# Writing the last group's second attention out by itself, in halves and in the first attention's buffers

**Profiler page.** The page is one execution under the profiler, slowest core; times in us unless marked ns, Lnnn a source line. Parts: engine busy times, 40 slices in busy tenths (PEclk is TensorE's granted clock), DMA queues, the critical chain, the costliest instruction groups (busy, mean ns, idle before and its releaser), DMA issues.

```text
span 583.6 us, 15065 instructions
## 1 busy us (share of the span) xinstructions
PE 544.2 (93%) x3792; PEld 452.0 (77%) x3825; DVE 447.8 (77%) x1652; ACT 418.4 (72%) x1102; POOL 232.1 (40%) x449
## 2 busy tenths in 40 slices
PE   6678999999999999999999999999977999999993
PEld 5556678777787878778777787767756799999993
DVE  3766979889898898988989888776555377777777
ACT  1355667878878788787887878877643578888883
POOL 6222214442434424334243342331322036666665
PEclk8999999999999999999999999999999799999998
DMA  8504325052250522505235051230320377777732
GB/s 202 121 14 151 95 69 165 6 160 83 82 163 1 162 79 84 159 4 162 71 91 163 0 163 35 76 110 9 102 72 2 120 223 242 247 236 218 221 119 72
DMA packets 78834, 66.46 MB, mean 114 GB/s; under 512 B 9916, under 2 KB 64460, under 8 KB 78796
## 3 DMA queue, kind: packets, MB, share of 16 engines
q1 hardware_dynamic: 65562, 60.60, 34.0%
q10 hardware_dynamic: 13234, 5.42, 3.4%
HBM read 61.57 MB, written 4.42 MB: 113 GB/s over the span
## 4 chain that ended last, share of the span: by engine, by line
PE 78%; issue 6%; DVE 5%; POOL 5%; ACT 4%; ACTq 1%; DVEq 0%; POOLq 0%
PE bank L1496 14%; PE bank L1483 13%; PE wide L206 5%; PE bank L1728 5%; PE bank L1738 4%; PE wide L1728 4%; PE wide L239 4%; PE wide L1738 4%; PE bank L1475 3%; PE bank L1476 3%; PE bank L1477 3%; PE wide L231 2%; PE wide L199 2%; PE wide L1524 2%; PE wide L220 2%
## 5 line engine op out<-in xcount | busy, mean ns | idle before, releaser
L1496 PE MATMUL bank<-w,h2w 128*128 128x128 f32 x768 | 104.2, 279 | 1.8 <-DVE h2w L1080 1.8
L1496 PEld LDWEIGHTS bank<-w,h2w 128*128 128x128 f32 x768 | 94.8, 192 | 6.9 <-DVE h2w L1080 3.0
L1483 PE MATMUL bank<-h,w 128*128 128x512 f32 x192 | 98.8, 596 | 0.3 <-ACT h L821 0.3
L816 ACT ACTIVATE h<-bank,b 128x512 f32<-128x512 f32 x96 | 66.3, 690 | 41.7 <-PE bank L1483 41.5
L821 ACT ACTIVATE h<-bank,b 128x512 f32<-128x512 f32 x96 | 66.0, 688 | 12.9 <-PE bank L1477 12.7
L1080 DVE TENSOR_TENSOR h2w<-h,wide_w 128x512 f32<-128x512 f32 x96 | 64.8, 676 | 8.2 <-ACT h L816 8.0
L1475 PE MATMUL bank<-xnTh,w1h 128*128 128x512 f32 x96 | 66.9, 697 | 0.0
L100 POOL TENSOR_TENSOR route_var_eps<-route_mean_var,eps 128x4 f32<-128x4 f32 x16 | 10.4, 651 | 115.2 <-DVE route_mean_var L93 115.1
L100 POOL TENSOR_TENSOR at_var_eps<-at_mean_var,eps 128x4 f32<-128x4 f32 x32 | 12.9, 403 | 94.0 <-DVE at_mean_var L93 94.0
L268 ACT ACTIVATE at_pr<-at_lk,at_nm 128x128 f32<-128x128 f32 x128 | 41.3, 414 | 3.6 <-DVE at_nm L303 3.6
L206 PE MATMUL wide<-at_wc,at_xT 128*128 128x130 f32 x256 | 36.0, 286 | 5.1 <-ACT at_xT L247 5.1
(11 more groups left out here) (264 smaller groups left out, 1364.0 us busy)
## 6 DMA issues: line engine op xcount, KB each, us to landing
wide_w<-w_scratch SPq DMA_DIRECT2D x96, 256.0 KB, 4.5
mask<-in_L_ffn_W SPq DMA_DIRECT2D x124, 128.0 KB, 2.4
x<-in_x SPq DMA_DIRECT2D x16, 256.0 KB, 5.1
adj_in<-in_adj SPq DMA_DIRECT2D x16, 256.0 KB, 5.8
wide_w<-bmix_scratch SPq DMA_DIRECT2D x16, 256.0 KB, 3.6
xin<-in_x SPq DMA_DIRECT2D x15, 256.0 KB, 5.6
out<-at_pr ACTq DMA_DIRECT2D x8, 256.0 KB, 3.1
out<-at_prT ACTq DMA_DIRECT2D x7, 256.0 KB, 2.8
```

Of the source, the lines that this page charges most:

```text
L816: a.activation(h2[:, e % 2, :], b_h2[:, :], ACT.Relu, bias=b2[:, e:e + 1]).then_inc(h2_ready, 1)
L1483: pe.matmul(b_h2[:, :], w2[:, e, :], h1[:, e % 2, :], start=True, stop=True).then_inc(l2_done, 1)
L1496: last = pe.matmul(b_out[:, s], h2w[:, e % 2, s], w3[:, e, :], start=False, stop=(e == E0 - 1), skip_group_check=True)
```

**Starting point.**

| | us |
|---|---|
| median of 3 runs | 587.17 (584.67 to 588.05) |
| the profiled execution | 585.35, span 583.6 |
| TensorE busy, of the span | 544.2 (93%) |
| VectorE, ScalarE, GpSimd busy | 447.8 (77%), 418.4 (72%), 232.1 (40%) |
| TensorE busy from 320 to 340 | 19.93 of 20.00 |
| TensorE busy from 425 to 430, 430 to 435, 435 to 440 | 3.28, 3.21, 3.02 of 5.00 each |

**Computes.**

```python
x = x + gat0(layernorm(x), adj)      # Wh = h W; e_ij = leaky_relu(f_i + f_j), masked by adj
                                     # softmax over j, alpha @ Wh, elu
x = x + moe0(layernorm(x))           # router, 6 experts of three layers, top 2 by softmax, per node
x = x + gat1(layernorm(x), adj)      # the same form as gat0, other weights
x = x + moe1(layernorm(x))           # logits = mean over the nodes of a graph @ Wr + br;
                                     # softmax, scale by load (summed over all graphs), softmax,
                                     # top 2 of 8 experts per graph; y = gelu(x W1) W2; layer norm of the sum
```

**Change tried.** Rounds 16 and 17 of TensorE, ScalarE and VectorE are replaced by one function per engine, late_attention. It runs the second attention of group 15 in at0's SBUF tiles (whose own work has ended) and in PSUM banks that are idle by then: the transposed input in b_h2, the scores and the transposed probabilities in b_h2 and b_out, the projections and sums in b_at0 and b_misc. From the projection's scaling on, VectorE and ScalarE work on two graphs at a time. The last expert matmuls stand ahead of group 14's transposes of probabilities, and the input's measuring ahead of group 14's y. Group 14's pooled sums, like group 15's, are now made by TensorE from x, rstd and the shift; the normalized copies and transposes of both come behind the sums. GpSimd's drain follows: its split is that of at0, and the norm of group 15's pooling uses the router's buffers (rn).

```diff
+    late_xT = b_h2
+    late_z = [b_h2[:, lane[0]], b_out[:, lane[1]]]
+    late_parts = [b_at0[:, 0:2 * STRIDE].rearrange("p (t c) -> p t c", t=2),
+                  b_misc[:, 0:2 * STRIDE].rearrange("p (t c) -> p t c", t=2)]
...
                 if i0 == N:
-                    attn_pool_split(at1, p, zero, N - 1)
+                    attn_pool_split(at0, p, zero, N)
                 if live("attn1", i0, -1) and not last(i0):
                     attn_pool_negative(at1, p, x, const_ready, i - 2)
                 if live("attn1", i0) and i0 != N:
                     attn_pool_split(at1, p, zero, i - 1)
-                if live("pool", i0):
+                if last(i0):
+                    norm_root(rn, p, eps, minus_half, N, rn["xn_ready"])
+                    p.wait_ge(rn["rstd_ready"], N + 1)
+                    p.tensor_tensor(rn["shift0"][:, :], rn["mv"][:, :, 0], rn["rstd"][:, :], ALU.mult)\
+                        .then_inc(rn["shift_step"], 1)
+                    p.wait_ge(rn["shift_step"], 1)
+                    p.tensor_tensor(rn["shift"][:, :], rn["shift0"][:, :], minus_one[:, :], ALU.mult)\
+                        .then_inc(rn["shift_step"], 1)
+                    p.tensor_copy(rstd3[:, (N - 1) * GG:N * GG], rn["rstd"][:, :])
+                elif live("pool", i0):
                     g = i - 2
                     norm_root(pn, p, eps, minus_half, g, pn["xn_ready"])
                     norm_shift(pn, p, minus_one, g)
...
+            def late_attention():
+
+                attn_act_prT(at1, a, N - 2)
+                a.wait_ge(at0["xT_done"], N + 1)
+                a.activation(at0["xT"][:, :], late_xT, ACT.Copy).then_inc(at0["xT_ready"], 1)
+                attn_act_elu(at1, a, N - 2)
+                a.wait_ge(at0["rows_done"], N + 1)
+                a.activation(at0["rows"][:, :], b_out.bitcast(BF16)[:, 0:P], ACT.Copy).then_inc(at0["rows_ready"], 1)
+                for q in range(2):
+                    a.wait_ge(at0["z_done"], N + 1 + q)
+                    need(a, at0["x_ready"], N)
+                    a.activation(at0["lk"][:, lane[q]], late_z[q], ACT.Copy).then_inc(at0["z_ready"], 1)
+                for q in range(2):
+                    a.wait_ge(at0["lk_ready"], N + 1 + q)
+                    a.wait_ge(at0["nm_ready"], N + 1 + q)
+                    for t in range(2 * q, 2 * q + 2):
+                        c = slice(t * P, (t + 1) * P)
+                        last_t = a.activation(at0["pr"][:, c], at0["lk"][:, c], ACT.Exp, bias=at0["nm"][:, t:t + 1])
+                    last_t.then_inc(at0["pr_ready"], 1)
+                for q in range(2):
+                    a.wait_ge(at0["prT_done"], N + 1 + q)
+                    a.activation(at0["prT"][:, lane[q]], late_z[q], ACT.Copy).then_inc(at0["prT_ready"], 1)
+                for q in range(2):
+                    a.wait_ge(at0["y_ready"], N + 1 + q)
+                    a.activation(at0["lk"][:, lane[q]], at0["y"][:, lane[q]], ACT.Exp).then_inc(at0["yexp_ready"], 1)
+                    a.wait_ge(at0["yexp_ready"], N + 1 + q)
+                    a.activation(at0["lk"][:, lane[q]], at0["lk"][:, lane[q]], ACT.Relu, bias=1.0, scale=-1.0)\
+                        .then_inc(at0["yneg_ready"], 1)
+
             def body(i, i0):
+                if i0 == N:
+                    late_attention()
...
 
-            a.wait_ge(msum_done, 1)
-            a.activation(msum[:, NG - GG:NG], b_pool[:, 0:GG], ACT.Copy).then_inc(msum_ready, 1)
+            a.wait_ge(msum_done, 2)
+            a.activation(msum[:, NG - 2 * GG:NG], b_pool[:, 0:2 * GG], ACT.Copy).then_inc(msum_ready, 1)
             a.wait_ge(head_dve, 2)
             a.activation(hd[:, 3, :], hd[:, 0, :], ACT.Exp, bias=hd[:, 2, 0:1]).then_inc(head_act, 1)
+            a.wait_ge(p_xnT_done, N - 1)
+            a.activation(xnT3[:, cols(N - 2)], late_xT, ACT.Copy).then_inc(xnT3_ready, 1)
             a.wait_ge(p_xnT_done, N)
...
 
+            def late_attention():
+
+                v.wait_ge(l3_done, N * E0)
+                v.wait_ge(at1["x_ready"], N - 2)
+                v.tensor_tensor(xe[:, 1 - N % 2, :], b_out[:, :], x[:, cols(N - 1)], ALU.add).then_inc(x_experts_ready, 1)
+                measure(at1["norm"], N - 1, x_experts_ready, N, lambda t: xe[:, 1 - N % 2, t * P:(t + 1) * P])
+                attn_dve_y(at1, v, N - 2)
+                v.wait_ge(at0["wh_done"], N + 1)
+                v.wait_ge(at1["norm"]["rstd_ready"], N)
+                for q in range(2):
+                    t2 = slice(2 * q, 2 * q + 2)
+                    half = v.tensor_tensor(at0["wh"][:, t2, 1:P + 3], late_parts[q][:, :, 0:WIDE],
+                                           at1["norm"]["rstd"][:, t2].unsqueeze(2).broadcast_to([P, 2, WIDE]), ALU.mult)
+                half.then_inc(at0["wh_ready"], 1)
+                attn_dve_positive(at1, v, xe[:, N % 2, :], const_ready, N - 2)
+                for q in range(2):
+                    t2 = slice(2 * q, 2 * q + 2)
+                    v.wait_ge(at0["z_ready"], N + 1 + q)
+                    v.scalar_tensor_tensor(at0["lk"][:, lane[q]], at0["lk"][:, lane[q]], SLOPE, at0["lk"][:, lane[q]],
+                                           ALU.mult, ALU.max).then_inc(at0["lk_ready"], 1)
+                    v.wait_ge(at0["lk_ready"], N + 1 + q)
+                    v.tensor_reduce(at0["nm"][:, t2], tiles(at0["lk"][:, :])[:, t2, :], AX, ALU.max, negate=True)\
+                        .then_inc(at0["nm_ready"], 1)
+                measure(pn, N - 2, at1["x_ready"], N - 1)
+                for q in range(2):
+                    t2 = slice(2 * q, 2 * q + 2)
+                    v.wait_ge(at0["agg_done"], N + 1 + q)
+                    v.reciprocal(at0["rsum"][:, t2], late_parts[q][:, :, 0]).then_inc(at0["rsum_ready"], 1)
+                    v.wait_ge(at0["rsum_ready"], N + 1 + q)
+                    v.tensor_tensor(tiles(at0["y"][:, :])[:, t2, :], late_parts[q][:, :, 1:P + 1],
+                                    at0["rsum"][:, t2].unsqueeze(2).broadcast_to([P, 2, P]), ALU.mult)\
+                        .then_inc(at0["y_ready"], 1)
+                for q in range(2):
+                    v.wait_ge(at0["y_ready"], N + 1 + q)
+                    v.scalar_tensor_tensor(at0["prT"][:, lane[q]], at0["y"][:, lane[q]], 0.0, xe[:, 1 - N % 2, lane[q]],
+                                           ALU.max, ALU.add).then_inc(at0["elu_ready"], 1)
+                for q in range(2):
+                    xh = slice((N - 1) * GW + 2 * q * P, (N - 1) * GW + 2 * (q + 1) * P)
+                    v.wait_ge(at0["elu_ready"], N + 1 + q)
+                    v.wait_ge(at0["yneg_ready"], N + 1 + q)
+                    v.tensor_tensor(x[:, xh], at0["prT"][:, lane[q]], at0["lk"][:, lane[q]], ALU.subtract)\
+                        .then_inc(at0["x_ready"], 1)
+                measure(rn, N, at0["x_ready"], N + 2, x_tile(N - 1))
+                v.wait_ge(r_xnT_done, N)
+                norm_apply(pn, v, buf_tile(r_xn), x_tile(N - 2), N - 2)
+                v.wait_ge(p_xnT_done, N - 2)
+                norm_apply(rn, v, buf_tile(p_xn), x_tile(N - 1), N)
+
             def body(i, i0):
+                if i0 == N:
+                    late_attention()
+                if i0 >= N:
...
 
-            def busy_drain(i0, count):
-                if i0 >= N:
-                    busy(b_h1, count)
-
...
 
+            def late_attention():
+
+                layer3(N * E0 - 1, E0 - 1)
+                attn_pe_transpose_probs(at1, pe, ident, N - 2)
+                pe.wait_ge(x_experts_ready, N)
+                pe.wait_ge(at0["y_ready"], N)
+                for t in range(GG):
+                    last_t = pe.transpose(late_xT[:, t * P:(t + 1) * P], xe[:, 1 - N % 2, t * P:(t + 1) * P], ident[:, :])
+                last_t.then_inc(at0["xT_done"], 1)
+                attn_pe_aggregate(at1, pe, N - 2)
+                pe.wait_ge(at0["xT_ready"], N + 1)
+                pe.wait_ge(wrow_ready, N)
+                for t in range(GG):
+                    last_t = pe.matmul(late_parts[t // 2][:, t % 2, 0:WIDE], at0["xT"][:, t * P:(t + 1) * P],
+                                       at1["wc"][:, :], start=True, stop=True, skip_group_check=True)
+                last_t.then_inc(at0["wh_done"], 1)
+                busy(b_h1, 10)
+                pe.wait_ge(at0["split_step"], 4 * N + 4)
+                pe.transpose(b_out.bitcast(BF16)[:, 0:P], at0["src"][:, :], identb[:, :]).then_inc(at0["rows_done"], 1)
+                busy(b_h1, 2)
+                pe.wait_ge(at0["rows_ready"], N + 1)
+                for q in range(2):
+                    pe.matmul(late_z[q], identb[:, :], mask[:, (N - 1) * GW + 2 * q * P:(N - 1) * GW + 2 * (q + 1) * P],
+                              start=True, stop=False, skip_group_check=True)
+                    pe.matmul(late_z[q], at0["rows"][:, :], spread[:, 0, 2 * q:2 * q + 2, :].rearrange("p t d -> p (t d)"),
```

(97 more changed lines are left out.)

**Forecast.** No engine is full: one chain of short dependent steps bounds the drain, TensorE the last layer behind it. Savings of 2.1, 1.3 and 1.6 us make 5.0 at x, less 0.3, about 4.6 at the logits: 582.6 us, range 579.8 to 585.8.

**After the run.** New time over old: 0.9877, so faster.

The changed kernel took 580.21 us (median of 6 runs, 579.75 to 581.19) beside 587.49 us of the kernel before (584.67 to 590.44): a ratio of 0.9877, 95% interval 0.9847 to 0.9907. In a second comparison it was 580.81 beside 586.92 us, 0.9902 (0.988 to 0.9923). The gain is 6 to 7 us, where 4.6 us were forecast.

A forecast was written before the change was run, and what follows sets the result against it.

The forecast's parts named there:

- The start of the drain: Last expert matmuls to scaled projections: reordering about 1.0 us, free bank 1.6, transposes of xe 2.6 earlier, 2.1 left.
- The loss of 0.5 us: At the scaled projections: 2.6 us shrinks to 2.1, as group 14's sums precede the projection and GpSimd's root comes last.
- The halves: Softmax to x: no wait for group 14's measuring, overlapping halves, fewer steps before the sums; about 1.3 plus 1.6 us.
- The sum at x: At group 15's x, the savings along the chain make 5.0 us.
- The end: From x on: group 14's transposes give back 0.3 us, logits about 4.6 earlier, head and last layer follow unchanged.
- The clock: TensorE in the drain: fewer fillers may bring the clock's fall earlier, stretching pooled sums and transposes 1 to 2 us; uncounted.
- The way to no gain at all: Clock falls already in the softmax, twenty filling matmuls at half speed hold the pooled sums back, chain gains nothing: 587.5 us.

**Why the prediction was right in direction and nearly in size.**

The forecast was 582.6 us, 4.6 less than before, in a range of 579.8 to 585.8; 580.21 and 580.81 us were measured, both in the range's lower part. The main cause is the one forecast: the drain is a single chain of dependent steps, and the change shortened it. Counted from the last multiplication by the gates, the indices of the experts came after 24.17 us instead of 29.10, 4.9 us earlier, and the last matmul after 142.75 instead of 148.17 (means of two traces each), 5.4 us earlier.

**The start of the drain.** Forecast was 1.0 us by the last expert matmuls' place ahead of the transposes, 1.6 by the free bank in place of the wait for group 14's y, 2.6 together at the transposes of group 15's input (xe), of which 2.1 would be left at the scaled projections, because GpSimd's reciprocal root would come last there. The traces show 0.85 us by the order, 1.51 by the wait, 2.36 at the transposes and 2.39 at the scaled projections. The loss of 0.5 us did not come: VectorE did wait for the root last, for 0.36 us, but the root itself was ready 2.47 us earlier, above all because xe came earlier and its variance is measured ahead of y now. With the old order and a wait for y put back, the free bank kept, the scaled projections came 2.17 us later and the kernel took 584.1 us; no run put the shared bank back alone. The wait that went is one that sharing a PSUM bank asks for: the Trainium skill, in PSUM — Partial Sum Buffer, section "PSUM bank collisions raise a hardware error", gives the rule to guard PSUM with semaphores by bank and quadrant, or simply by bank, and not by address. The traces agree as far as they go, with 0.77 us of idle TensorE behind y in the shared bank and 0.35 us behind xe alone in the free one; no run here shows a collision.

**The halves.** The forecast put about 1.3 us of saving on the softmax and 1.6 on the steps from there to x. It came to 0.85 and 1.78 us (lead of 2.39 at the projections, 3.24 at the exponentials, 5.02 at x). The sizes were near, but the split of causes was off: the 1.6 us counted a transposition and seven filling matmuls removed ahead of the sums, beside the overlap of halves. With the last group taken whole but at full clock, x came 2.61 us later than with the halves and, from the copied rows to x, only 0.40 us sooner than before (9.94 against 10.34). Not all of these 2.6 us are new: the kernel before already took this group's y, elu and x in halves, and from the end of the sums to x it needed 2.85 us, the whole form 3.06 and the changed kernel 2.20. So the halves that the change added carry some 2.4 us, and all that was moved out of the way on this stretch some 0.6.

**The sum at x.** The forecast's 5.0 us were measured as 5.02, but by luck: its three terms of 2.1, 1.3 and 1.6 us came to 2.39, 0.85 and 1.78, and the errors cancel.

**The end.** The forecast let group 14's transposes ahead of the logits give back 0.3 us. They gave back almost nothing: the lead was 5.02 us at x and 5.00 at the logits. This is the mis-sized term by which 4.6 instead of 5.0 us were forecast there (5.0 less 0.3 is 4.7). The head and the last layer were forecast unchanged. The head kept a lead of 4.93 us at the indices, but another 0.5 us went between the last layer's first and last matmul (117.4 to 116.9 us, means). All of it lies in that layer's first sixteen matmuls, here in the kernel before and in the changed one:

```profile
456.74 3.53 PE L1728 MATMUL bank<-xnT,mask 128*128 128x128 f32 x16 [0.33 <-ACT mask L999]
```

```profile
453.04 3.10 PE L1835 MATMUL bank<-xnT,mask 128*128 128x128 f32 x16 [0.32 <-ACT mask L1039]
```

In the second traces they took 3.37 and 2.77 us, and 2.05 us where the granted clock was 1.00; behind them the layer took 113.9 us in all four. TensorE's half clock, which began in the head, reached less far into the last layer with the change: 0.53 over 458 to 460 us before, where the layer began at 456.74, and 0.68 over 454 to 456 now, where it began at 453.04.

**The clock.** The forecast named an earlier fall of TensorE's clock as the danger, 1 to 2 us on the pooled sums and transposes, and took no term for it. It put the fall of the kernel before down to a thinner stretch ahead of it, but TensorE was busy for 2.29 us of the four before 452, hardly thinner than the 3.02 of five from 435 to 440, where the clock stayed at 1.00. In one of the two traces of the changed kernel the granted clock did fall, to 0.50 over 442 to 444 us, in the other it was 1.00; the indices came after 24.17 and 24.18 us. The fall was free because the twenty filling matmuls, 4.01 us in it against 2.34 without, ended about when the last reciprocal root was ready. So this step missed where it put the cost, and was right to leave it out of the sum. The way to no gain at all that the forecast described, with the clock falling around the softmax, came nearest in the change without its halves: it gained nothing (587.85 us), and it took 582.0 us when more filling matmuls kept the clock at 1.00 in the trace. Its own trace had the fall, but there the fillers held the pooled sums back by 0.2 us only (0.9 with the old order put back), and the last matmul came 2.2 us later than in the changed kernel; where its typical execution lost the rest, no trace shows. The Trainium skill, in TensorE: Matmul & The Clock Gate, section "What's actually happening", states that "the default state is throttled, and activity releases the throttle"; the traces agree, with 1.00 and 0.50 of full speed (2.4 and 1.2 GHz) as the two levels, and idle stretches ahead of the falls.

**What stays open.** The medians of the kernel before and the changed one differ by 7.3 and 6.1 us, the traces by 5.4 to the last matmul. The second interval (0.988 to 0.9923, 4.5 to 7.0 us) holds 5.4, the first (5.5 to 9.0) just misses it. Ahead of the drain, where nothing was changed, the last multiplication ended anywhere between 425.6 and 429.2 us in eight traces, so a us or two can hide there; what the longer first comparison consists of was not found.

**What to carry to other kernels.**

Where the tail of a pipeline is one chain of small steps on several engines, a bank of its own for the next step and an order by who is waited for are worth about as much as splitting the work in halves: some 2.2 and 2.4 us here, and in the traces they add up. Count such steps from an event that both traces share, not from the start of the span. And look at TensorE's granted clock before judging a variant of a thin stretch: without more filling matmuls, the form that takes the last group whole seemed to cost 7.6 us, with them 1.2 to 1.8, and 2.1 in the traces.

**What the runs showed of the hardware that was not expected.**

Half clock can outlast the idle stretch that began it. With the old order put back, in the one execution traced, TensorE was busy for 2.00 of every 2 us from 456 on and still had 0.50 until 468; in the kernel before, the fall of 452 was over by 460. The last layer took 121.56 us with the long fall, 117.3 to 117.5 in the kernel before, and 116.0 and 116.5 in the two executions without one. What decides its length was not tried.

A tiny GpSimd instruction takes nearly thrice as long beside some VectorE instructions. The timeline of the kernel before:

```profile
437.70 0.66 DVE L299 SCALAR_TENSOR_TENSOR at_lk<-at_lk 128x512 f32<-128x512 f32 x1
437.87 0.56 POOL L100 TENSOR_TENSOR pool_var_eps<-pool_mean_var,eps 128x4 f32<-128x4 f32 x1 [1.52 <-DVE pool_mean_var L93]
```

And of the changed kernel:

```profile
430.62 0.20 POOL L100 TENSOR_TENSOR at_var_eps<-at_mean_var,eps 128x4 f32<-128x4 f32 x1 [9.03 <-DVE at_mean_var L93]
...
432.70 0.68 DVE L318 SCALAR_TENSOR_TENSOR at_prT<-at_y,xe 128x512 f32<-128x512 f32 x1
432.86 0.61 POOL L333 TENSOR_TENSOR at_src<-at_wh,zero 128x8 bf16<-128x8 f32 x1 [0.95 <-DVE at_wh L1208]
```

L100 takes 0.20 us alone, 0.56 beside a VectorE instruction with two SBUF inputs (L299), and 0.21 beside VectorE instructions with one such tensor (L128, at 443.84 us in the changed kernel). In the rows of 0.56 and 0.61 us the GpSimd instruction ends within 0.1 us after the VectorE one. The split's first step (L333) was 0.23 us before and 0.61 now, since the change put L318 right beside it on the chain; the lead over the kernel before fell from 2.39 us at the scaled projections to 2.02 at the copied rows by it. The Trainium skill, in SBUF — State Buffer, section "SBUF: two separate sides", tells of a pair of ports that a VectorE instruction with two SBUF inputs and a GpSimd instruction that reads SBUF take in turn, whole instruction by whole instruction; the rows agree.
